# Self-attention loop: norm columns taken in two steps, chunk banks exchanged, fill work behind the values' products in the last pairs, unread products in the first stage

### Which function is being tuned?

```python
def _layer_norm(x, g, b):
    m = jnp.mean(x, axis=-1, keepdims=True)
    v = jnp.mean(jnp.square(x - m), axis=-1, keepdims=True)
    return (x - m) * jax.lax.rsqrt(v + EPS) * g + b

def _attention(x, ctx, wq, wk, wv, wo, bo):      # self-attention: ctx is x
    q = (x @ wq).reshape(B, N, HEADS, DHEAD).transpose(0, 2, 1, 3)
    ...
    sim = jnp.einsum('bhid,bhjd->bhij', q, k) * SCALE
    attn = jax.nn.softmax(sim, axis=-1)
    out = jnp.einsum('bhij,bhjd->bhid', attn, v)
    return out.transpose(0, 2, 1, 3).reshape(B, N, INNER) @ wo + bo

n = _layer_norm(x, ln1_g, ln1_b)
x = x + _attention(n, n, a1_wq, a1_wk, a1_wv, a1_wo, a1_bo)
```

### What does the change do?

The columns of a norm are taken out of PSUM in the fill slot (`take_columns`) and split in a step of its own (`fill_rest`): in even slots behind `add_sums`, in odd slots behind `max_rows`; the rows of the next group follow the split. TensorE's wait for the slot's bank is now for the taking alone. Chunks 0 and 2 use banks 4 and 5, chunks 1 and 3 banks 2 and 3; `emptied` moves behind the scores of chunk 0 or 2, and the fill work waits for the exponentials of chunk 1 or 3 instead of 0 or 2. In the last two steps of the last element the values' products come ahead of the fill work. In the first block four products that nobody reads are written to bank 7 in slot 15 of each of three elements, and in slot 16 of the first.

```diff
-                two = scores[:, 2 + 2 * (c % 2):4 + 2 * (c % 2), :].rearrange("p h q -> p (h q)")
+                two = scores[:, 4 - 2 * (c % 2):6 - 2 * (c % 2), :].rearrange("p h q -> p (h q)")
...
-            def to_columns(s, turned, to, n, rows, done):
+            def take_turned(s, turned, to):
                 for m in range(2):
-                    nc.vector.tensor_scalar(to[:, m, :], turned[m], gain[:, s, m:m + 1], shift[:, s, m:m + 1],
-                                            ALU.mult, ALU.add).then_inc(dve.up(), 1)
-                own()
+                    last = nc.vector.tensor_scalar(to[:, m, :], turned[m], gain[:, s, m:m + 1], shift[:, s, m:m + 1],
+                                                   ALU.mult, ALU.add)
+                last.then_inc(cols_taken.up(), 1)
+
+            def split_columns(to, n, rows, done):
+                need_at(cols_taken, cols_taken.count)
                 nc.vector.tensor_copy(n_hi[:, n, rows], to[:, 0, :]).then_inc(dve.up(), 1)
                 nc.vector.tensor_copy(n_tail[:, n, rows], to[:, 1, :]).then_inc(dve.up(), 1)
                 own()
...
-            def norm_columns(l, i, one):
+            def take_columns(l, i, one):
                 need_at(ln_tr, RT * l + i + 1)
                 if RT * l + i:
                     need_at(n_ready, RT * l + i)
-                to_columns(l // B + 1, (one[:, 0:P], one[:, P:2 * P]), cols, l % 2, slice(i * P, (i + 1) * P), n_ready)
+                take_turned(l // B + 1, (one[:, 0:P], one[:, P:2 * P]), cols)
+
+            def norm_columns(l, i, one):
+                take_columns(l, i, one)
+                split_columns(cols, l % 2, slice(i * P, (i + 1) * P), n_ready)
...
                 if norm and 7 <= k <= 10:
-                    norm_columns(l, k - 7, bank[3])
-                if norm and 7 <= k <= 9:
-                    norm_rows(l, k - 6)
+                    take_columns(l, k - 7, bank[3])
...
+            def fill_rest(b, k):
+                l = b + 1
+                if element(b) and 7 <= k <= 10:
+                    split_columns(cols, l % 2, slice((k - 7) * P, (k - 6) * P), n_ready)
+                if element(b) and 7 <= k <= 9:
+                    norm_rows(l, k - 6)
...
                 fill(b, 2 * p)
                 add_sums(g - 1)
+                fill_rest(b, 2 * p)
                 row_max(g + 2, 0)
                 row_max(g + 2, 1)
                 query_rest(g + 3)
                 fill(b, 2 * p + 1)
                 max_rows(g + 1)
+                fill_rest(b, 2 * p + 1)
...
+            def unread(one, n):
+                for _ in range(n):
+                    mm(one, w0q[0][:, 0:P], w0q[1][:, 0:BANK], start=True, stop=True)
...
+                if after and (u == 15 or u == 16 and not past):
+                    unread(bank[7], 4)
...
-                out = [bank[2 + 2 * (c % 2) + h] for h in range(2)]
+                out = [bank[4 - 2 * (c % 2) + h] for h in range(2)]
...
                 if norm and 7 <= k <= 10:
-                    need_at(n_ready, RT * l + k - 6)
+                    need_at(cols_taken, RT * l + k - 6)
...
                 leading_scores(g + 1, 2)
+                key_scores(g, 0)
                 emptied(*((b, 2 * p - 1) if p else (b - 1, 2 * PAIRS - 1)))
-                key_scores(g, 0)
                 key_scores(g, 1)
                 leading_scores(g + 1, 3)

                 if live(g):
                     need_at(mrow_ready, g + 1)
-                    need_at(exp_done, RT * g + 1)
                 keys(g + 2)
-                fill(b, 2 * p)
+
+                late = b == B - 1 and 2 * p >= 16
+                if not late:
+                    if live(g):
+                        need_at(exp_done, RT * g + 2)
+                    fill(b, 2 * p)
                 mix_values(g - 1, 0)
                 mix_values(g - 1, 1)
+
+                if late:
+                    need_at(exp_done, RT * g + 2)
+                    fill(b, 2 * p)
                 if live(g + 2):
                     need_at(k_split, g + 3)
                 sum_keys(g - 1)
                 leading_scores(g + 2, 0)
+                key_scores(g, 2)
                 emptied(b, 2 * p)
-                key_scores(g, 2)
                 key_scores(g, 3)
                 leading_scores(g + 2, 1)

                 if live(g - 1):
                     need_at(sum_added, g)
-                if live(g):
-                    need_at(exp_done, RT * g + 3)
                 queries(g + 3)
-                fill(b, 2 * p + 1)
+                if not late:
+                    if live(g):
+                        need_at(exp_done, RT * g + 4)
+                    fill(b, 2 * p + 1)
                 mix_values(g - 1, 2)
                 mix_values(g - 1, 3)
+                if late:
+                    need_at(exp_done, RT * g + 4)
+                    fill(b, 2 * p + 1)
```

More of the change, by code:

```diff
@@ L320, in build @@
         ln_tr = sig("ln_tr")
+        cols_taken = sig("cols_taken")
         n_ready = sig("n_ready")
```

### What does the profiler show before the change?

One profiled execution on the slowest core, in us unless ns is written; L12 is line 12 of the kernel. 1 busy time (PEld: TensorE's weight loads), 2 busy tenths in 40 slices (PEclk: granted clock), 3 DMA queues, 4 the chain that ended last, 5 costly groups with the idle time before them and its releaser, 6 DMA issues.

```text
span 1204.3 us, 18355 instructions
## 1 busy us (share of the span) xinstructions
PE 1115.3 (93%) x7156; PEld 692.6 (58%) x7156; DVE 806.5 (67%) x1561; ACT 496.3 (41%) x724; POOL 496.5 (41%) x288
## 2 busy tenths in 40 slices
PE   7689988889999999999999999998988999999898
PEld 5344444355555655556555565554555676776777
DVE  5465768676777667666676667766238787778584
ACT  2446554534445334443344433343234434343211
POOL 5425371409644454444444656445303423122000
PEclk9699998899999999999999999998998999999999
DMA  6010102000000000000000000011000000000001
GB/s 142 1 45 1 45 1 56 1 1 1 1 2 1 1 1 1 1 23 1 1 1 1 22 1 1 1 40 49 25 1 12 23 1 1 1 1 1 1 12 33
DMA packets 17716, 16.63 MB, mean 14 GB/s; under 512 B 4428, under 2 KB 15072, under 8 KB 17632
## 3 DMA queue, kind: packets, MB, share of 16 engines
q1 hardware_dynamic: 15200, 13.84, 4.1%
q10 hardware_dynamic: 2431, 1.63, 0.5%
HBM read 14.15 MB, written 1.31 MB: 13 GB/s over the span
## 4 chain that ended last, share of the span: by engine, by line
PE 78%; DVE 13%; issue 4%; ACT 3%; DMA 0%; POOL 0%; SPq 0%; DVEq 0%; ACTq 0%
PE scores L1941 10%; PE scores L1900 9%; PE scores L1534 6%; PE scores L1576 4%; PE scores L1882 4%; PE scores L2114 4%; PE scores L1904 3%; PE scores L1535 3%; PE scores L1536 3%; PE scores L1975 3%; PE scores L1537 3%; PE scores L2216 3%; PE scores L2228 3%; PE scores L2242 2%; PE scores L1954 2%
## 5 line engine op out<-in xcount | busy, mean ns | idle before, releaser
L1290 DVE TENSOR_REDUCE nmax<-scores 128x2 fp32r<-128x1024 f32 x160 | 195.6, 1222 | 63.6 <-PE scores L1882 63.4
L854 ACT ACTIVATE prob<-scores 128x1024 f32<-128x1024 f32 x108 | 105.6, 1026 | 157.3 <-PE scores L1904 157.3
L641 POOL TENSOR_TENSOR ksum<-prob 128x1024 f32<-128x1024 f32 x27 | 64.8, 2401 | 220.9 <-PE scores L1954 179.6
L693 ACT ACTIVATE attnT<-scores 13x512 f32<-13x512 f32 (+2 forms) x142 | 83.7, 589 | 170.4 <-PE scores L1941 79.6
L665 POOL TENSOR_TENSOR prob<-prob,inv 128x616 f32<-128x616 f32 x40 | 50.8, 1269 | 191.6 <-DVE inv L1451 191.6
L1941 PE MATMUL scores<-prob,vals 128*64 128x512 f32 x432 | 104.6, 605 | 0.0
L854 ACT ACTIVATE probT<-scores 128x1024 f32<-128x1024 f32 x52 | 50.9, 1026 | 79.2 <-PE scores L1904 79.2
L1900 PE MATMUL scores<-q_hi,k_hi 64*128 64x512 f32 x320 | 65.5, 403 | 10.7 <-issue 8.5
L1882 PE MATMUL scores<-k_hi,q_hi 64*128 64x512 f32 x320 | 71.9, 445 | 2.4 <-DVE nmax L1290 1.4
L1904 PE MATMUL scores<-mrow,ones_r 64*128 64x512 f32 x320 | 66.3, 408 | 7.8 <-DVE mrow L1296 7.6
L645 POOL TENSOR_TENSOR ksum<-ksum,prob 128x1024 f32<-128x1024 f32 x27 | 64.4, 2384 | 5.0 <-ACT prob L854 3.0
(11 more groups left out here) (333 smaller groups left out, 2609.9 us busy)
## 6 DMA issues: line engine op xcount, KB each, us to landing
resid<-x ACTq DMA_DIRECT2D x4, 320.0 KB, 6.9
w2v<-L_xattn_a_wv SPq DMA_DIRECT2D x1, 1280.0 KB, 6.9
w2k<-L_xattn_a_wk SPq DMA_DIRECT2D x1, 1280.0 KB, 5.5
out<-attnT SPq DMA_DIRECT2D x4, 320.0 KB, 2.5
wo<-L_xattn_a_wo SPq DMA_DIRECT2D x1, 800.0 KB, 5.1
w2o<-L_xattn_a_wo SPq DMA_DIRECT2D x1, 800.0 KB, 8.5
w_room<-L_xattn_a_wq SPq DMA_DIRECT2D x2, 320.0 KB, 3.1
w_room<-L_xattn_a_wq SPq DMA_DIRECT2D x8, 80.0 KB, 3.0
```

The source lines that it names most:

```text
L641: nc.gpsimd.tensor_tensor(total, a[:, 0:2 * BANK], a[:, 2 * BANK:4 * BANK], ALU.add)\
L693: nc.scalar.activation(out, in_, ACT.Copy, scale=scale).then_inc(done.up(), 1)
L854: nc.scalar.activation(ring[(2 * g + c // 2) % 3][:, half:half + 2 * BANK], two, ACT.Exp)\
L1290: nc.vector.tensor_reduce(nmax[:, g % 2, i, 0:D1 + 1:D1], scores[:, 0:2, :], X, ALU.max, negate=True)\
```

### What were the times without the change?

| what | value |
|---|---|
| median of 3 timed runs | 1208.15 us (1206.23 to 1210.6) |
| the profiled execution's own time, and its span | 1206.08 us, 1204.3 us |
| TensorE busy | 1115.3 us (93%) |
| VectorE busy | 806.5 us (67%) |
| ScalarE busy | 496.3 us (41%) |
| GpSimd busy | 496.5 us (41%) |
| chain that ended last | PE 78%, DVE 13%, issue 4%, ACT 3% |
| 30 to 60 us | PE busy 21.15 us, granted clock 0.68 |
| 180 to 240 us | PE busy 52.55 us, granted clock 0.89 |
| 480 to 880 us | PE busy 383.88 us of 400, granted clock 0.99 |

### Faster or slower?

Slower: a run takes 4.7% more time than it did.

The changed kernel takes 1265.89 us (median of 4 runs, 1265.87 to 1266.24) against 1207.19 us for the kernel before on the same chip: a ratio of 1.0471, 95% interval 1.0432 to 1.0509. It is slower by 58.7 us. The profiled execution took 1265.9 us, with a span of 1264.2 us.

The account below looks back on a forecast made before the run. TensorE was taken to bound the self-attention loop. 56 us of even-slot stops plus 5 of low clock minus 13 of gains made 48 us slower: 1255 us, range 1218 to 1268.

Parts of the forecast that it names:

- the gain in the odd slots: Odd norm slots: the split behind the maximum rows avoids GpSimd's addition; TensorE gets back 10 us over eight slots.
- the low clock: TensorE behind the even slots' stops: some us at low clock, 5 in the sum.
- the unread products: Added products that nobody reads, in the first block: they about fill existing gaps, 0 us.
- The moved bank waits: TensorE's waits for a bank, moved by the change: a gain of 2 or 3 us more.
- the exchanged waits for exponentials: Added waits for a later exponential about cancel those removed: 0 us.
- The even slots: The split behind the sums loses to GpSimd's additions; leading scores wait 7 us in each of eight slots, 56 us.
- a gain of 13: Savings subtracted in the sum: 10 us from the odd slots, the rest from moved bank waits.
- The rival in which only the first conversion is held: Even slots: each costs 3 us, time about 1220 us; no chance of its own given.
- the one in which VectorE gets through between the additions: Even slots cost nothing and the 13 us stay: 1196 us; chance of a faster kernel 0.14.

### Why was the prediction right, and which of its terms were off?

The changed kernel is slower because in the even norm slots the split of the columns, moved behind the sums, runs beside GpSimd's three additions and is held by them; the row maximum behind it comes late, and TensorE stands still eight times, 55.3 us in all, and runs slowly behind. The prediction had this path. Three of its terms were mis-sized: the gain in the odd slots, the low clock and, as far as the profiles go, the unread products.

**What bounds the odd slots: right, but the gain was too large.** The prediction said that in the kernel before the first conversion of the odd slots is held by a GpSimd addition, that the split behind the maximum rows avoids it, and that TensorE gets 10 us back over eight slots. The conversion did fall from 1.85 to 0.21 us. But with the even slots' split put back, so that of the norm work only the odd slots' part is changed, the steps that hold the norm slots took 186.8 us in all against 189.8 before: 3 us. The stop was exchanged for another of its size: before, TensorE waited 8.5 us in eight places for the bank, and now it waits 10.1 us in eight places for the row maximum behind the split; its waits for the copied maximum rows stayed too, at 7.0 us after 7.6. This term was mis-sized. The slot whose timeline stands ahead was the longest of the eight, 1.83 us; the other seven stops for the bank were 0.89 to 1.12.

**The unread products: given as 0, by the profiles too little.** The first copy of maximum rows, at the end of the first stage, came at 261.72 and 265.08 us in the two profiles without them, and between 258.11 and 260.00 us in the four with them. The granted clock of 150 to 210 us was 1.00 in all four with them, and 0.94 and 0.97 in the two without. The rows, before and then changed (busy us of the five engines; the clock is the third figure from the end, 0.94 and 1.00):

```profile
150.00:210.00 60.00, 52.67 (x339) 25.69 (x332) 42.69 (x101) 32.49 (x51) 29.27 (x15) 0.94 0.10 28
```

```profile
150.00:210.00 60.00, 52.76 (x352) 26.13 (x348) 43.36 (x102) 34.34 (x53) 29.28 (x15) 1.00 0.10 28
```

The profiles put the gain between 1.7 and 7 us; no run took these products out alone, so its size stays rough, and that they are its cause is not shown. The moved bank waits were given 2 or 3 us, and the exchanged waits for exponentials nothing; no run tells the two apart. The 27 steps without norm slots became 4.4 us shorter together.

**The even slots: right, and the main cause.** The prediction said that the split, moved behind the sums, starts together with GpSimd's three back-to-back additions, that three of its instructions lose to one addition each, and that the row maximum behind it and so TensorE come 7 us late, eight times: 56 us. This is what happened: eight stops, 55.3 us in all, and it is the cause of the 58.7 us. In the kernel before, the even slots' split was done ahead of the additions, and its first conversion took 0.23 us (the same slot 8 whose first addition starts at 627.14):

```profile
625.41 0.23 DVE L972 CAST n_hi<-cols 128x128 fp32r<-128x128 f32 x1
```

The split's instructions over the loop of the changed kernel (busy us, mean ns, and idle us before; half of the 16 are odd slots, where they take 0.21 to 0.29 us):

```profile
L980 DVE TENSOR_TENSOR n_tail<-cols,n_tail 64x128 fp32r<-64x128 f32 x16 | 21.5, 1342 | 0.2
L976 DVE CAST n_hi<-cols 128x128 fp32r<-128x128 f32 x16 | 19.7, 1231 | 0.0
L979 DVE TENSOR_TENSOR n_lo<-cols,n_hi 128x128 fp32r<-128x128 f32 x16 | 18.8, 1176 | 0.5
...
L977 DVE CAST n_tail<-cols 128x128 fp32r<-128x128 f32 x16 | 3.4, 216 | 0.0
```

Putting only this split back, with the norm rows of slot 8, gave 1193.71 us, a ratio to the kernel before of 0.9847 instead of 1.0471. Moving only these in the kernel before cost 60 us (1272.59 against 1212.42 us, one run). And with the order of every engine left as changed but the additions held until split and norm rows were done, the ratio was 0.9999: at least some 57 us of the 75 us between 1.0471 and 0.9847 go with the overlap itself, the low clock behind the stops included, and not with the order. One detail failed: both conversions and the first subtraction were to lose. In fact the second conversion slipped through between two additions (0.21 us) and the second subtraction was held instead (up to 2.40 us). That hardly changed the sum, since three instructions were held all the same. The reading behind it, a second conversion of 0.73 us that lost to GpSimd, came from one slot with a conversion of weights on GpSimd beside it; in the other seven odd slots of the kernel before it took 0.21 to 0.26 us.

The Trainium skill, "SBUF — State Buffer", section "Who interferes with whom", says that VectorE shares a pair of ports with GpSimd: a VectorE instruction that copies, converts or scales within SBUF in a fast mode contends for the pair, and whichever engine issues second is blocked for the whole of the other's instruction; a VectorE instruction with two operands in SBUF contends with a GpSimd instruction that reads SBUF. The traces agree: these kinds were held (conversions 2.24 to 2.26 us, subtractions 2.31 to 2.40, norm rows 2.38 instead of 0.21 to 0.34), while the row maximum, which reads from PSUM, took 1.21 to 1.23 us also where it ran beside an addition.

**The low clock: seen, but too small.** Some 5 us were allowed for TensorE's clock after the stops. Between the changed kernel and the one with the even split put back, the steps with norm slots differ by 257.1 - 186.8 = 70.3 us, TensorE's waits for row maxima by 64.5 - 10.1 = 54.4 us. The other 16 us go with the clock, which is read from the two traces and was not tried by itself: granted 0.94 in the loop instead of 0.99, and 0.63 us for a product of usually 0.40 behind every one of the eight long stops.

**The sum.** The terms were 56 us of stops, 5 of low clock and a gain of 13: 48 us were forecast, 58.7 measured, 1265.89 us inside the range of 1218 to 1268. The stops were right (55.3 us) and the clock too small (16 us). That the gain of 13 us came near is luck: by the profiled spans the kernel with the even split put back is 12.6 us shorter than the kernel before (18.7 us by the medians), but only 3.0 of the 12.6 come from the norm slots; 4.5 come from the other steps of the loop, 3.6 from the time before the first copy of maximum rows and 1.5 from the time behind the last one. The rival in which only the first conversion is held (3 us for each even slot) did not come about, as three instructions were held; nor did the one in which VectorE gets through between the additions: one of the four instructions did, in one slot two. The values' products ahead of the fill work in the last two steps were given nothing and were not tried alone.

### What carries over to other kernels?

Before work is moved out of one wait, look at what runs on the other engines in its new place: here the even slots' split met no GpSimd addition where it was and three where it went, because the same products that release VectorE's sums release GpSimd. Look also at what stands behind the moved work on its own engine; here that was the row maximum, on which the next scores wait with no slack. The better form is visible in the runs: leave the split where GpSimd is idle (the even slots as they were, the odd ones moved), 1193.71 us against 1212.42, of which the norm slots give 3 us in the profiles. And a stop can come back under another name: in the odd slots the 8.5 us for the bank became 10.1 us for the row maximum.

### What did the runs show of the hardware?

In the changed kernel a VectorE instruction that started under a GpSimd addition and was held by it ended within 0.2 us of the addition's end: 2.24 to 2.40 us, whatever its own 0.2 to 0.3 us. Between the first two additions, 0.08 us apart (0.28 in one slot), the second conversion, of 0.21 us, got through in all eight even slots; in the slot with 0.28 the first subtraction did as well (0.29 us), and the third addition then held the first instruction of the norm rows instead (2.32 us). The loss goes both ways: with the even split put back, a bias addition on VectorE that began 0.20 us ahead of a GpSimd addition kept its 0.82 us, and the addition lasted 2.85 us instead of 2.38. Holding GpSimd back by 1.4 to 2.3 us did not end the overlap, it moved it: with the additions held until the norm rows were done, the bias addition in slot 11, begun under the second addition, lasted 1.47 to 1.50 us instead of 0.81 in three of the four elements. And a TensorE stop of 7.8 us was followed by some 5 us of products at about half rate: the eight long stops, 55.3 us in all, came with another 16 us of low clock, while the products behind the eight stops of 1.15 and 1.16 us kept their 0.40 us. With the even split put back, the products behind its one stop of 1.97 us took 0.63 us too.
